# A recommender tower (cross layers and MLP) on one core: layer 1 in two pieces around the replicas, other places for the stores

## Chip, cores, metric

One core of a Trainium2 chip. The metric is the device time of one execution in microseconds (us); lower is better.

## What is computed

The batch has 512 samples, each with 24 ids. Every id fetches a row of 16 floats from its own table. Three cross layers follow, then a small MLP. Cut to what matters:

```python
e = jnp.stack([tbl_0[ids[:, 0]], ..., tbl_23[ids[:, 23]]], axis=1)   # 512 x 24 x 16
Xk = X0 = e
for W in (W0, W1, W2):                       # (24*24, 64), (24*64, 64), (24*64, 64)
    Wr = W.reshape(24, Xk.shape[1], 64)
    Xk = jnp.einsum('bfd,bhd,fho->bod', X0, Xk, Wr)
    outs.append(Xk.sum(axis=2))
h = jnp.concatenate(outs + [dense_ctx], axis=1)     # 512 x 208
h = jnp.maximum(h @ W_top1 + b_top1, 0.0)
h = jnp.maximum(h @ W_top2 + b_top2, 0.0)
y = h @ W_top3
```

So a layer multiplies each of the 24 fields with each row of the layer before, element by element in b and d, and mixes the products with a matrix.

## The kernel before, in words

The batch is cut into 19 units: units 0 to 5 have 16 samples, units 6 to 18 have 32 (`SIZES`). The five engines each run their own program over the units and meet at semaphores. Order on an engine is the order of its code; nothing is scheduled by a tool.

**The supply line.** GpSimd gathers rows (L207 to 211): 3 indirect DMAs in a small unit, 6 in a large one, in unit order without a pause. When all gathers of a unit have landed in `emb`, ScalarE's queue stores it to `x0_rows` in HBM in two DMAs, `store` (L139): the three thirds i of the fields (L147), and the first third once more (L148). ScalarE itself waits for the gathers (L143), with all that stands behind. When the store has landed, SyncE's queue loads the unit (L152 to 183): for each third i one tile by column v (`by_v`, into `rx`) and one by row u (`by_u`, into `ax`), each replicated over the partitions by the source's access pattern, and `x0i` for the outer sums. The order is by_v(0), by_v(1), by_u(0), by_u(1), by_u(2), by_v(2), x0i. `rx` has 4 buffers, `ax` 5.

**Layer 1.** VectorE multiplies `ax` by `rx` in one operation per unit (`layer1`, L215, L222), TensorE reduces the product with W0 into `x1_ps` (`main1`, L293), ScalarE copies it to `x1_sb` (`x1_copy`).

**Layer 2.** TensorE replicates X1 over the partitions into the PSUM tile `ring` (`replicate`, L304, matmuls at L312). VectorE multiplies `ring` by each third of `ax` (`layer2(u, i)`, L236, three operations), TensorE reduces with W1 into `x2_ps` (`main2(u, i)`, L324), ScalarE copies to `x2_sb` (`x2_copy`). There is one `ring`, so the replicas of unit u+1 wait for the third product of unit u.

**Layer 3** is computed as sums over outer products: TensorE turns X2 and x0 (`x2_by_column`, `x0_by_column`), ScalarE copies X2 (`x2t_copy`) and builds a block-diagonal tile `bd` with 8 operations (`bd_build`, L487), TensorE multiplies them (`outer_sums(u)`, L358), and ScalarE copies the result (`g_copy`). The MLP ends the program.

**Order within a unit.** On TensorE: main2(u-1, 2), main2(u, 0), outer_sums(u-2), main2(u, 1), main1(u+1), the two turns, replicate(u+1). On VectorE: layer2(u, 0), layer2(u, 1), layer1(u+1), layer2(u, 2), the sum of X1 (L267). `SWITCH` changes this: above it main1(u+1) stands ahead of main2(u, 0), and layer1(u+2) is done behind layer2(u, 2). At u = SWITCH VectorE does both layer 1 of u+1 and of u+2.

On ScalarE the code is as follows, and three tables say behind which step of unit u which unit is stored (in the kernel before, MID_STORES always stands ahead of the X1 copy of the small form):

```python
EARLY_STORES = {0: 3, 1: 4, 3: 6, 6: 9, 7: 10, 8: 11}
MID_STORES = {4: 7, 5: 8}
LATE_STORES = {1: 5, 8: 12, 9: 13, 10: 14, 11: 15, 12: 16, 13: 17, 14: 18}
```

Of the kernel before, what the change touches and what calls it, by code (L numbers as in the profile page):

```python
# [38 lines left out]
def dlrm_tower(nc, table, ids, dense_t, w0a, w0b, w1, w2, wt1a, wt1z, wt1d, bt1, wt2, bt2, wt3,  # L39
# [12 lines left out]
    with ExitStack() as ctx:  # L52
# [98 lines left out]
        def _(sp):
            def load(u):  # L152
# [5 lines left out]
                def by_v(i):  # L158
                    src = rows[i * U:i * U + V].rearrange("v (a n) -> v a n", a=1)
                    sp.dma_start(rx[:, u % RXB, i * m:(i + 1) * m],  # L160
                                 src.to_broadcast([V, U, m])).then_inc(rx_in[u % RXB], 16)

                def by_u(i):
                    src = rows[i * U:(i + 1) * U].rearrange("(a u) n -> a u n", a=1)
                    sp.dma_start(ax[:, u % AXB, i * m:(i + 1) * m],
                                 src.to_broadcast([V, U, m])).then_inc(ax_in[u % AXB], 16)

                sp.wait_ge(stored[u], 16)
# [34 lines left out]
        def _(pool):  # L203
            pool.wait_ge(idx_ready, 1)
            for u in range(UNITS):
                first = STARTS[u] * F // 128
                for g in range(first, first + I * SIZES[u] // 16):  # L207
# [3 lines left out]
                    ).then_inc(gathered[u], 16)  # L211

        @block.vector
        def _(dve):
            def layer1(u):  # L215
                n = SIZES[u]
                m = n * I * D
                dve.wait_ge(rx_in[u % RXB], landed(u, RXB, I))
                dve.wait_ge(ax_in[u % AXB], landed(u, AXB, I))
                if u >= 2:  # L220
                    dve.wait_ge(l1_done, u - 1)
                nc.vector.tensor_tensor(z1[:, u % 2, :, 0:n * D],  # L222
                                        ax[:, u % AXB, 0:m].rearrange("p (i x) -> p i x", i=I),
                                        rx[:, u % RXB, 0:m].rearrange("p (i x) -> p i x", i=I),
                                        ALU.mult).then_inc(z1_done, 1)
# [376 lines left out]
```

## Time and profile before

| what | value |
|---|---|
| device time, 3 runs | 204.3, 207.37, 207.68 us, median 207.37 |
| the profiled execution | 202.43 us, span from first to last instruction 200.6 us |
| TensorE (PE) matmul busy | 177.6 us, 89% |
| VectorE (DVE) busy | 146.0 us, 73% |
| GpSimd (POOL) busy, gathers until 134 us | 101.9 us, 51% |
| ScalarE (ACT) busy | 67.5 us, 34% |
| granted TensorE clock | 1.000 of full speed |

How to read it: the time of an execution has 1.8 us more than the span. Shares are averages over the start (until about 20 us, when data first arrives), the small units (until about 54 us), the large ones, and the MLP (the last 24 us). Where an engine is idle the timeline gives the wait in brackets, with what ended it. Rows marked ACTq or SPq are DMA issues on ScalarE's and SyncE's queues; they show the issue, not the landing.

### The profile page before, as it was taken

What the parts mean: (1) busy time and instruction counts of PE and PEld (TensorE: products, weight loads), DVE (VectorE), ACT (ScalarE), POOL (GpSimd) and SP (SyncE); (2) the same over time, 40 slices, a digit from 0 to 9 for tenths busy, and PEclk for the clock granted to TensorE, in tenths of its full rate; (3) what the DMA queues carried; (4) which work ended last, traced back from release to release, by engine and by line L of the source; (5) the groups of instructions that cost most, each with busy time, mean ns of one, the idle gap of its engine ahead of it and who ended that gap; (6) DMA issues with size and microseconds to landing.
All of it is one profiled execution on the core that took longest, in us unless ns stands there. A gap on an engine that the chain in (4) does not pass through costs nothing.

```text
span 200.6 us, 4709 instructions
## 1 busy us (share of the span) xinstructions
PE 177.6 (89%) x1905; PEld 124.6 (62%) x1905; DVE 146.0 (73%) x111; ACT 67.5 (34%) x237; POOL 101.9 (51%) x100
## 2 busy tenths in 40 slices
PE   0098998898979898979999999999999998999995
PEld 0076777776655656646667666666767665676653
DVE  1003889786697979998999999999999978710212
ACT  3000224554314242152434516153452524430220
POOL 3777787777877787878787878750000000000000
PEclk9999999999999999999999999999999999999999
DMA  4367867686699598895995959685799000000000
GB/s 110 79 146 160 218 158 194 166 205 173 181 227 255 117 265 219 233 241 115 246 235 136 255 139 248 176 207 159 205 271 351 22 3 5 0 0 3 0 0 0
DMA packets 33991, 30.70 MB, mean 153 GB/s; under 512 B 14769, under 2 KB 23345, under 8 KB 33970
## 3 DMA queue, kind: packets, MB, share of 16 engines
q1 hardware_dynamic: 20562, 28.56, 50.0%
q0 software_dynamic: 3072, 0.79, 5.8%
q10 hardware_dynamic: 10336, 1.05, 4.2%
q8 instruction: 15, 0.25, 0.6%
q14 instruction: 6, 0.05, 0.1%
HBM read 29.34 MB, written 1.05 MB: 151 GB/s over the span
## 4 chain that ended last, share of the span: by engine, by line
PE 56%; POOL 17%; DMA 9%; issue 8%; DVE 5%; ACT 2%; SPq 1%; ACTq 0%; DVEq 0%
PE x_ps L324 27%; POOL emb L208 17%; PE x_ps L300 6%; PE ring L312 5%; PE ps L358 5%; DVE z L236 4%; DMA ax<-x_rows 4%; PE x_ps L417 3%; DMA x_rows<-emb 3%; PE ps L344 2%; DMA emb<-table,idx_sb 2%; PE ring L372 2%; ACT bd L487 2%; PE x_ps L436 2%; DMA ids_sb<-ids 1%
## 5 line engine op out<-in xcount | busy, mean ns | idle before, releaser
L236 DVE TENSOR_TENSOR z<-ring,ax 128x2048 f32<-128x2048 f32 (+1 forms) x57 | 108.6, 1947 | 16.0 <-PE ring L312 14.5
L208 POOL DMA_INDIRECT emb<-table,idx_sb x96 | 101.7, 1060 | 31.8 <-issue 28.9
L324 PE MATMUL x_ps<-z,w_sb 128*64 128x256 f32 (+1 forms) x912 | 94.6, 349 | 7.7 <-DVE z L236 4.0
L324 PEld LDWEIGHTS x_ps<-z,w_sb 128*64 128x64 f32 x912 | 59.3, 137 | 33.8 <-ACT x_sb L455 8.6
L487 ACT ACTIVATE bd<-ps,mask_sb 128x96 f32<-128x96 f32 (+1 forms) x152 | 36.9, 429 | 9.1 <-issue 9.1
L222 DVE TENSOR_TENSOR z<-ax,rx 128x1536 f32<-128x1536 f32 (+1 forms) x19 | 28.4, 1497 | 13.1 <-DMA rx<-x_rows 13.1
L455 ACT ACTIVATE x_sb<-x_ps 128x256 f32<-128x256 f32 (+1 forms) x38 | 13.6, 363 | 46.9 <-PE x_ps L300 38.6
L300 PE MATMUL x_ps<-z,w_sb 128*64 128x256 f32 (+1 forms) x228 | 24.2, 346 | 0.9 <-DVE z L222 0.9
L455 ACT ACTIVATE g_sb<-ps 128x416 f32<-128x416 f32 (+1 forms) x19 | 8.8, 463 | 41.0 <-PE ps L358 30.3
L312 PE MATMUL ring<-x_sb,sel_sb 32*128 32x256 f32 (+1 forms) x304 | 19.3, 367 | 1.8 <-ACT x_sb L455 1.1
L300 PEld LDWEIGHTS x_ps<-z,w_sb 128*64 128x64 f32 x228 | 15.3, 137 | 6.9 <-DVE z L222 1.9
L379 PE MATMUL ring<-sel_sb,eye_sb 128*128 128x256 f32 x20 | 6.8, 515 | 10.1 <-DMA x_rows<-emb 10.1
L312 PEld LDWEIGHTS ring<-x_sb,sel_sb 32*128 32x128 f32 x304 | 12.7, 184 | 4.7 <-ACT x_sb L455 2.7
L358 PE MATMUL ps<-bd,x2t 128*64 128x104 f32 x256 | 14.9, 253 | 0.5 <-ACT bd L487 0.5
L358 PEld LDWEIGHTS ps<-bd,x2t 128*64 128x64 f32 x256 | 13.5, 137 | 2.9 <-ACT bd L487 0.9
L379 PEld LDWEIGHTS ring<-sel_sb,eye_sb 128*128 128x128 f32 x20 | 5.3, 270 | 11.2 <-issue 10.1
L455 ACT ACTIVATE x2t<-ps 128x256 f32<-128x256 f32 (+1 forms) x19 | 6.6, 349 | 15.7 <-PE ps L344 15.7
L344 PE MATMUL ps<-eye_sb,x_sb 128*128 128x128 f32 x32 | 7.7, 306 | 0.0
L344 PEld LDWEIGHTS ps<-eye_sb,x_sb 128*128 128x128 f32 x32 | 3.4, 140 | 6.2 <-issue 6.1
L267 DVE TENSOR_REDUCE s<-x_sb 128x16 f32<-128x256 f32 (+1 forms) x19 | 7.0, 368 | 0.0
L417 PE MATMUL x_ps<-g_sb,w_sb 128*64 128x256 f32 x48 | 5.4, 381 | 0.0
L278 DVE COPY in_b<-x_ps 64x256 f32<-64x256 f32 x1 | 0.4, 427 | 6.5 <-PE x_ps L417 6.5
(43 smaller groups left out, 50.8 us busy)
## 6 DMA issues: line engine op xcount, KB each, us to landing
rx<-x_rows SPq DMA_DIRECT2D x39, 256.0 KB
ax<-x_rows SPq DMA_DIRECT2D x39, 256.0 KB
rx<-x_rows SPq DMA_DIRECT2D x18, 128.0 KB
ax<-x_rows SPq DMA_DIRECT2D x18, 128.0 KB
emb<-table,idx_sb POOLq DMA_INDIRECT x96, 2.7
w_sb<-w SPq DMA_DIRECT2D x2, 384.0 KB, 4.6
x_rows<-emb ACTq DMA_DIRECT2D x13, 48.0 KB, 5.3
x0i<-x_rows SPq DMA_DIRECT2D x13, 48.0 KB
```

Of the source, the lines that this page charges most:

```text
L208: nc.gpsimd.indirect_dma_start(out=emb[:, g, :], out_offset=None, in_=table[:, :], in_offset=bass.IndirectOffsetOnAxis(ap=idx_sb[:, g:g + ...
L222: nc.vector.tensor_tensor(z1[:, u % 2, :, 0:n * D], ax[:, u % AXB, 0:m].rearrange("p (i x) -> p i x", i=I), rx[:, u % RXB, 0:m].rearrange( ...
L236: nc.vector.tensor_tensor(z2[:, u % 2, i, 0:J * n * D].rearrange("p (j s n) -> p j s n", j=J, s=2), right[:, :, :, 0:n // 2 * D], left, AL ...
L300: mm = nc.tensor.matmul(x1_ps[s * H:(s + 1) * H, 0:ns], w0_sb[:, i], z1[:, u % 2, i, s * ns:(s + 1) * ns], start=(i == 0), stop=(i == I - 1))
L312: mm = nc.tensor.matmul(ring[:, t, jj * NS:jj * NS + ns], sel_sb[at, jj], x1_sb[at, u % 2, 0:ns], start=True, stop=True)
L324: mm = nc.tensor.matmul(x2_ps[s * H:(s + 1) * H, 0:ns], w1_sb[:, i, j], z2[:, u % 2, i, at], start=(i == 0 and j == 0), stop=(i == I - 1 a ...
L344: tp = nc.tensor.transpose(ps6[:, g * 128:(g + 1) * 128], x2_sb[:, g * 128:(g + 1) * 128], eye_sb[:])
L358: mm = nc.tensor.matmul(ps7[c * H:(c + 1) * H, q * GC:(q + 1) * GC], x2t[:, g, s * H:(s + 1) * H], bd[:, u % 2, q, c].rearrange("p k b -> ...
L379: nc.tensor.matmul(ring[:, k % 4, 0:256], eye_sb[:], sel_sb[:].rearrange("p j n -> p (j n)"), start=True, stop=True)
L417: mm = nc.tensor.matmul(bank[c * H:(c + 1) * H, 0:HALF], w2_sb[:, k], g_sb[:, k, c * HALF:(c + 1) * HALF], start=(k == 0), stop=(k == FH - 1))
L455: return nc.scalar.activation(dst, src, ACT.Copy)
L487: cp = nc.scalar.activation(bd[:, u % 2, 0:q, :, 0:FH, b], src, ACT.Copy, scale=mask_sb[:, b:b + 1])
```

## The change

- `AHEAD`: layer 1 of units 1 to 6, 9 and 10 is done in two operations. The first third (i = 0) is multiplied at the end of the unit two before, ahead of the sum of X1, the other two thirds where the whole stood. Each piece has semaphores of its own: `rx_first_in`, `ax_first_in` for third 0, `rx_in`, `ax_in` for the rest.
- SyncE's order of loads is now by_v(0), by_u(0), by_u(1), by_v(1), by_u(2), by_v(2), x0i.
- Units 0 to 2 (`TWO_STEP`) are stored in two steps: thirds 0 and 1 when their gathers have landed, then the copy of third 0, then third 2. SyncE starts loading behind the first step, and waits for the second ahead of by_v(1). Other units are stored as before.
- The stores stand elsewhere: in most units behind the X2 copy (EARLY_STORES), unit 6 behind X1 copy 4, unit 9 behind the g copy of unit 4. LATE_STORES is gone.
- In units 2 to 5 the outer sums and their copy stand ahead of main2(u, 0).
- SWITCH is 9 (it was 8), and WARM is 8 (it was 10): two dummy matmuls fewer.

```diff
-SWITCH = 8
-WARM = 10
+SWITCH = 9
+WARM = 8
 WARM_2 = 3
-FIRST_STORES = 3
-EARLY_STORES = {0: 3, 1: 4, 3: 6, 6: 9, 7: 10, 8: 11}
-MID_STORES = {4: 7, 5: 8}
...
+AHEAD = (1, 2, 3, 4, 5, 6, 9, 10)
+TWO_STEP = 3
+SUMS_FIRST = SMALL
+EARLY_STORES = {0: 3, 1: 4, 2: 5, 5: 7, 6: 8, 7: 10, 8: 11, 9: 12, 10: 13, 11: 14, 12: 15, 13: 16, 14: 17, 15: 18}
+MID_STORES = {3: 6, 6: 9}
...
+        def store_in_two(eng, u):
+
+            dst, src = stored_rows(u)
+            eng.wait_ge(gathered_front[u], 16 * 2 * (SIZES[u] // BO))
+            eng.dma_start(dst[:, 0:2], src[:, 0:2]).then_inc(stored_front[u], 16)
+            store_again(eng, u)
+            eng.wait_ge(gathered_back[u], 16 * (SIZES[u] // BO))
+            eng.dma_start(dst[:, 2], src[:, 2]).then_inc(stored_back[u], 16)
...
-                sp.wait_ge(stored[u], 16)
+                sp.wait_ge(stored_front[u], 16)
                 if u >= RXB:
                     sp.wait_ge(z1_done, u - RXB + 1)
                 by_v(0)
-                by_v(1)
                 if u >= AXB:
                     sp.wait_ge(z2_done, products(u - AXB, I - 1))
-                for i in range(I):
-                    by_u(i)
+                by_u(0)
+                by_u(1)
+                if u < TWO_STEP:
+                    sp.wait_ge(stored_back[u], 16)
+                by_v(1)
+                by_u(2)
                 sp.wait_ge(stored_again[u], 16)
                 by_v(2)
...
             layer1(0)
+            if 1 in AHEAD:
+                layer1(1, 0, 1)
             for u in range(UNITS):
                 n = SIZES[u]
                 layer2(u, 0)
                 layer2(u, 1)
                 if u <= SWITCH:
-                    layer1(u + 1)
+                    layer1(u + 1, 1 if u + 1 in AHEAD else 0, I)
                 layer2(u, 2)
                 if SWITCH <= u < LAST - 1:
                     layer1(u + 2)
+                elif u + 2 in AHEAD:
+                    layer1(u + 2, 0, 1)
...
-            pe.wait_ge(stored[0], 16)
+            pe.wait_ge(stored_back[0], 16)
...
+                if 2 <= u < SUMS_FIRST:
+                    outer_sums(u - 2)
                 main2(u, 0)
-                if u >= 2:
+                if u >= max(2, SUMS_FIRST):
                     outer_sums(u - 2)
...
-            for u in range(FIRST_STORES):
-                store(act, u)
+            store_in_two(act, 0)
+            store_in_two(act, 1)
             x1_copy(0)
+            store_in_two(act, 2)
             for u in range(UNITS):
                 if u >= 1:
                     x2_copy(u - 1)
+                if 2 <= u < SUMS_FIRST:
+                    g_copy(u - 2)
                 if u in EARLY_STORES:
                     store(act, EARLY_STORES[u])
                 if SWITCH < u < LAST:
                     x1_copy(u + 1)
-                if u >= 2:
+                if u >= max(2, SUMS_FIRST):
                     g_copy(u - 2)
-                if u in MID_STORES:
+                if u >= SMALL and u in MID_STORES:
                     store(act, MID_STORES[u])
                 if u <= SWITCH:
                     x1_copy(u + 1)
+                if u < SMALL and u in MID_STORES:
+                    store(act, MID_STORES[u])
                 if u >= 1:
                     x2t_copy(u - 1)
-                if u in LATE_STORES:
-                    store(act, LATE_STORES[u])
                 bd_build(u)
```

Three places of the new order. The first is VectorE from the start to the end of unit 0 (`z1<-ax,rx` is layer 1, `z2<-ring,ax` a product of layer 2, `s1<-x1_sb` the sum of X1), before:

```order
L222 TENSOR_TENSOR z1<-ax,rx 128x3x256 [waits ax_in_0,rx_in_0]
L236 TENSOR_TENSOR z2<-ring,ax 128x1024 [waits rep_done]
L236 TENSOR_TENSOR z2<-ring,ax 128x1024
L222 TENSOR_TENSOR z1<-ax,rx 128x3x256 [waits ax_in_1,rx_in_1]
L236 TENSOR_TENSOR z2<-ring,ax 128x1024
L267 TENSOR_REDUCE s1<-x1_sb 128x8 [waits x1_copied]
```

and after:

```order
L254 TENSOR_TENSOR z1<-ax,rx 128x3x256 [waits rx_in_0,ax_in_0,ax_first_in_0,rx_first_in_0]
L254 TENSOR_TENSOR z1<-ax,rx 128x256 [waits ax_first_in_1,rx_first_in_1]
L270 TENSOR_TENSOR z2<-ring,ax 128x1024 [waits rep_done]
L270 TENSOR_TENSOR z2<-ring,ax 128x1024
L254 TENSOR_TENSOR z1<-ax,rx 128x2x256 [waits ax_in_1,rx_in_1]
L270 TENSOR_TENSOR z2<-ring,ax 128x1024
L254 TENSOR_TENSOR z1<-ax,rx 128x256 [waits l1_done,ax_first_in_2,rx_first_in_2]
L305 TENSOR_REDUCE s1<-x1_sb 128x8 [waits x1_copied]
```

The first third of unit 1 has moved ahead of the products of unit 0, and that of unit 2 stands at the end of unit 0, ahead of the sum, with waits for two transfers only.

The second is ScalarE in unit 3, with store 6 (`x2_sb<-x2_ps` is the X2 copy of unit 2, `g_sb<-ps7` the g copy of unit 1, `x1_sb<-x1_ps` the X1 copy of unit 4). Before:

```order
L455 ACTIVATE x2_sb<-x2_ps 128x128 [waits x2_turned,l2_done]
L147 DMA x0_rows<-emb 128x3x32 [waits gathered_6]
L148 DMA x0_rows<-emb 128x32
L455 ACTIVATE g_sb<-ps7 128x2x13x8 [waits g_done]
L455 ACTIVATE x1_sb<-x1_ps 128x128 [waits s1_done,rep_done,l1_done]
L455 ACTIVATE x2t<-ps6 128x128 [waits g_done,x2_turned]
```

and after:

```order
L495 ACTIVATE x2_sb<-x2_ps 128x128 [waits x2_turned,l2_done]
L495 ACTIVATE g_sb<-ps7 128x2x13x8 [waits g_done]
L495 ACTIVATE x1_sb<-x1_ps 128x128 [waits s1_done,rep_done,l1_done]
L171 DMA x0_rows<-emb 128x3x32 [waits gathered_back_6,gathered_front_6]
L155 DMA x0_rows<-emb 128x32
L495 ACTIVATE x2t<-ps6 128x128 [waits g_done,x2_turned]
```

Store 6 has moved from behind the X2 copy to behind the X1 copy, past the g copy.

The third is ScalarE from the turned X2 of unit 7 on, in unit 8 (`x2t<-ps` is that copy, `bd<-ps,mask_sb` the building of bd of unit 8, `x_sb<-x_ps` the X2 copy of unit 8). Before:

```order
L455 ACTIVATE x2t<-ps 128x256 [waits g_done,x2_turned]
L147 DMA x_rows<-emb 128x3x32 [waits gathered_12]
L148 DMA x_rows<-emb 128x32
L487 ACTIVATE bd<-ps,mask_sb 128x8x12 [waits g_done,x0_turned]
L487 ACTIVATE bd<-ps,mask_sb 128x8x12 x7
L455 ACTIVATE x_sb<-x_ps 128x256 [waits x2_turned,l2_done]
```

and after:

```order
L495 ACTIVATE x2t<-ps 128x256 [waits g_done,x2_turned]
L527 ACTIVATE bd<-ps,mask_sb 128x8x12 [waits g_done,x0_turned]
L527 ACTIVATE bd<-ps,mask_sb 128x8x12 x7
L495 ACTIVATE x_sb<-x_ps 128x256 [waits x2_turned,l2_done]
L171 DMA x_rows<-emb 128x3x32 [waits gathered_back_12,gathered_front_12]
L155 DMA x_rows<-emb 128x32
```

Store 12 has moved from ahead of bd to behind the X2 copy; the stores of units 13 to 18 move in the same way.

## Rows read from the trace of the kernel before

**Rows 1.** Timeline of 0 to 20 us: start, us, engine, line, operation, out<-in, count
```profile
4.63 0.94 POOL L208 DMA_INDIRECT emb<-table,idx_sb  x1 [0.30 <-issue]
5.88 0.95 POOL L208 DMA_INDIRECT emb<-table,idx_sb  x1 [0.30 <-issue]
...
8.30 0.39 ACTq L147 DMA_DIRECT2D x_rows<-emb  x1
...
10.00 1.25 SPq L160 DMA_DIRECT2D rx<-x_rows  x2
```

**Rows 2.** Timeline of TensorE, 14 to 92 us: replicas (L312) and waits of units 1 to 3
```profile
23.99 0.73 PE L312 MATMUL ring<-x_sb,sel_sb 32*128 32x128 f32 x16 [0.19 <-ACT x_sb L455]
...
28.12 0.82 PE L300 MATMUL x_ps<-z,w_sb 128*64 128x128 f32 x12
...
29.32 0.73 PE L312 MATMUL ring<-x_sb,sel_sb 32*128 32x128 f32 x16
...
32.07 1.09 PE L324 MATMUL x_ps<-z,w_sb 128*64 128x128 f32 x16 [1.00 <-ACT x_sb L455]
...
35.43 0.73 PE L312 MATMUL ring<-x_sb,sel_sb 32*128 32x128 f32 x16
```

**Rows 3.** Units 6, 7, 8: stores, first loads, layer 1; replicas 6; DMA share
```profile
37.24 0.38 ACTq L147 DMA_DIRECT2D x_rows<-emb  x1
...
45.92 0.38 ACTq L147 DMA_DIRECT2D x_rows<-emb  x1
...
52.70 0.38 ACTq L147 DMA_DIRECT2D x_rows<-emb  x1
...
40.02 1.16 SPq L160 DMA_DIRECT2D rx<-x_rows  x2
...
49.72 2.30 SPq L160 DMA_DIRECT2D rx<-x_rows  x2
...
57.79 1.16 SPq L160 DMA_DIRECT2D rx<-x_rows  x2
...
50.35 1.75 DVE L222 TENSOR_TENSOR z<-ax,rx 128x1536 f32<-128x1536 f32 x1
...
59.80 1.75 DVE L222 TENSOR_TENSOR z<-ax,rx 128x1536 f32<-128x1536 f32 x1
...
69.51 1.75 DVE L222 TENSOR_TENSOR z<-ax,rx 128x1536 f32<-128x1536 f32 x1
...
54.18 1.15 PE L312 MATMUL ring<-x_sb,sel_sb 32*128 32x256 f32 x16
...
49.00:50.00 1.00, 0.58 (x12) 0.58 (x12) 1.00 (x2) 0.28 (x1) 0.77 (x1) 1.00 0.15 13
```

**Rows 4.** Timeline of TensorE and ScalarE around unit 8
```profile
73.60 1.15 PE L312 MATMUL ring<-x_sb,sel_sb 32*128 32x256 f32 x16 [0.26 <-DVE z L236]
...
83.40 1.15 PE L312 MATMUL ring<-x_sb,sel_sb 32*128 32x256 f32 x16
...
86.83 2.06 ACT L487 ACTIVATE bd<-ps,mask_sb 128x96 f32<-128x96 f32 x8 [3.12 <-issue]
```

**Rows 5.** The chain that ended last, in order of time: start, us, what
```profile
94.00 1.07 PE ring L312 x16
...
102.86 1.07 PE ring L312 x16
```

**Rows 6.** The tile view of rx: durations of layer 1, ns min/median/max
```profile
L222 DVE TENSOR_TENSOR z<-ax,rx x19: 947/1747/1759, 16.4 to 155.2; 128x1536 f32<-128x1536 f32 x13, 128x768 f32<-128x768 f32 x6
```

**Rows 7.** Timeline around unit 14: its store, loads and layer 1; the products of unit 11
```profile
102.82 0.38 ACTq L147 DMA_DIRECT2D x_rows<-emb  x1
...
108.40 1.16 SPq L160 DMA_DIRECT2D rx<-x_rows  x2
...
119.48 1.75 DVE L222 TENSOR_TENSOR z<-ax,rx 128x1536 f32<-128x1536 f32 x1
...
104.01 6.69 DVE L236 TENSOR_TENSOR z<-ring,ax 128x2048 f32<-128x2048 f32 x3 [0.18 <-PE ring L312]
```

More of the change, by code:

```diff
@@ L107, in dlrm_tower @@
         idx_ready = sem("idx_ready")
-        gathered = [sem("gathered_%d" % u) for u in range(UNITS)]
-        stored = [sem("stored_%d" % u) for u in range(UNITS)]
+        gathered_front = [sem("gathered_front_%d" % u) for u in range(UNITS)]
+        gathered_back = [sem("gathered_back_%d" % u) for u in range(UNITS)]
+        stored_front = [sem("stored_front_%d" % u) for u in range(UNITS)]
+        stored_back = [sem("stored_back_%d" % u) for u in range(TWO_STEP)]
         stored_again = [sem("stored_again_%d" % u) for u in range(UNITS)]
+        ax_first_in = [sem("ax_first_in_%d" % b) for b in range(AXB)]
+        rx_first_in = [sem("rx_first_in_%d" % b) for b in range(RXB)]
         ax_in = [sem("ax_in_%d" % b) for b in range(AXB)]
@@ L159, in by_v @@
                     src = rows[i * U:i * U + V].rearrange("v (a n) -> v a n", a=1)
[L160 to L161 removed]
+                    dma = sp.dma_start(rx[:, u % RXB, i * m:(i + 1) * m], src.to_broadcast([V, U, m]))
+                    dma.then_inc(rx_in[u % RXB] if i > 0 else rx_first_in[u % RXB], 16)
                 def by_u(i):
                     src = rows[i * U:(i + 1) * U].rearrange("(a u) n -> a u n", a=1)
[L165 to L168 removed]
+                    dma = sp.dma_start(ax[:, u % AXB, i * m:(i + 1) * m], src.to_broadcast([V, U, m]))
+                    dma.then_inc(ax_in[u % AXB] if i > 0 else ax_first_in[u % AXB], 16)
+                sp.wait_ge(stored_front[u], 16)
                 if u >= RXB:
@@ L206, in _ @@
                 first = STARTS[u] * F // 128
-                for g in range(first, first + I * SIZES[u] // 16):
+                back = first + 2 * (SIZES[u] // BO)
+                for g in range(first, first + I * (SIZES[u] // BO)):
                     nc.gpsimd.indirect_dma_start(
@@ L210, in _, with layer1 @@
                         in_offset=bass.IndirectOffsetOnAxis(ap=idx_sb[:, g:g + 1], axis=0),
-                    ).then_inc(gathered[u], 16)
+                    ).then_inc(gathered_front[u] if g < back else gathered_back[u], 16)
         @block.vector
         def _(dve):
[L215 to L219, printed above, removed]
-                if u >= 2:
[L221 to L225, printed above, removed]
+            def layer1(u, first=0, end=I):
+                m = SIZES[u] * D
+                if first == 0:
+                    dve.wait_ge(rx_first_in[u % RXB], landed(u, RXB, 1))
+                    dve.wait_ge(ax_first_in[u % AXB], landed(u, AXB, 1))
+                    if u >= 2:
+                        dve.wait_ge(l1_done, u - 1)
+                if end == I:
+                    dve.wait_ge(rx_in[u % RXB], landed(u, RXB, I - 1))
+                    dve.wait_ge(ax_in[u % AXB], landed(u, AXB, I - 1))
+                tt = nc.vector.tensor_tensor(
+                    z1[:, u % 2, first:end, 0:m],
+                    ax[:, u % AXB, first * m:end * m].rearrange("p (i x) -> p i x", i=end - first),
+                    rx[:, u % RXB, first * m:end * m].rearrange("p (i x) -> p i x", i=end - first), ALU.mult)
+                if end == I:
+                    tt.then_inc(z1_done, 1)
             def layer2(u, i):
```

16 lines of the change are left out of this document (10 added, 6 removed).

## The prediction, made before the changed kernel ran

> **What bounds the kernel now.** I read the page first (busy shares and the table of 40 slices), then the timeline engine by engine, and after that the tile view of the layer-1 operands. From 84 us on TensorE never rests: a unit of 32 samples takes 102.86 - 94.00 = 8.86 us [rows 5], which is the sum of its matmuls, and VectorE finishes each unit's products a little early. Nothing in the change shortens that stage. Before it the time is made by loops that run through several engines, and by a supply line: gather (GpSimd), store (ScalarE's queue), loads (SyncE's queue), first product of layer 1 (VectorE, L222). I call R(u) the start of the replica matmuls (L312) of unit u; it is the beat of the program. R(1) 23.99, R(2) 29.32, R(3) 35.43 [rows 2], R(6) 54.18 [rows 3], R(8) 73.60, R(9) 83.40 [rows 4], R(10) 94.00, R(11) 102.86 [rows 5]. A time saved early is worth something only if it still stands at R(11).
>
> **The start: -1.25 us.** The first store is issued at 8.30, after three gathers, and the first load at 10.00 [rows 1]: 1.70 later. Gathers start 1.25 apart (4.63, 5.88 [rows 1]), so two gathers have landed at about 7.05. The front store goes out then, the first load at 8.75. Of unit 0 the second x operand (by_v(1)) and the last (by_u(2)) wait for the back store, issued at 8.30 as before and landed by about 10.2, when SyncE, at 0.63 us a load, has just issued three: no wait. The price is one more store issue on ScalarE's queue per unit 0 to 2 (0.4 to 0.6 us each), which nothing waits for there. The dummy matmuls start as before, on the back store, and are two fewer, so they end before main1(0). R(0) and R(1) come 1.25 earlier: R(1) = 22.74. (From unit 5 on SyncE's wait for the products of unit u-5 stands ahead of one more load, by_v(1); those products are done four beats before, so it costs nothing.) Bounds: 0 (the loads lag their issues anyway) to -1.5.
>
> **Small units: the split of layer 1 gives nothing, the stores and outer sums do.** One L222 of 768 elements a partition takes 0.95, of 1536 1.75 (smallest and median in [rows 6]), so 0.15 is fixed and 256, 512, 1024 elements cost 0.42, 0.68, 1.22. The split takes 0.27 to 0.53 out of the stretch between the two halves of a unit's products. But main1(2) starts at 28.12 without any idle time noted [rows 2]: it queued behind main2(1,1), not behind layer 1. The loop is replicas, two layer-2 products, main2(u,1), main1(u+1), copy, replicas: 29.32 - 23.99 = 5.33 [rows 2], and layer 1 lies beside it. What the small units do lose is in the next beat, 35.43 - 29.32 = 6.11: main2(2,0) starts at 32.07 after 1.00 of waiting for the X2 copy [rows 2], as ScalarE had issued store 5 and built bd before it. That store now stands behind the copy, and the outer sums fill the wait. So units 1 to 4 beat at 5.33. I add 0.3 for unit 2, whose front store now stands behind the first X1 copy and lands about 0.5 later, and 0.1 for unit 3: R(2) 28.4, R(3) 33.85, R(4) 39.2, R(5) 44.55. Against the old pace that is 2 to 3 us won by unit 5.
>
> **Units 6 to 8: where it is given back.** The second order listing above shows store 6 behind X1 copy 4, which is issued just ahead of R(4): 38.9, against 37.24 before [rows 3], though its gathers land no later. Landing took 40.02 - 37.24 = 2.78, and the loads were over by about 49.1, as the DMA share of 49 to 50 is 0.15 [rows 3]: 9.05 after the first was issued. The same sums give the first load of unit 6 at 41.7 and all loads at 50.75. Layer 1 of unit 6 is wanted in the middle of unit 5, at 44.55 + 3.1 = 47.6, and its first piece even before R(5). So VectorE waits, in order, first for the first two transfers (to about 46.1), then for the rest to 50.75. From there the second piece 1.22, main1(6) 1.5, copy 0.4 and hand-overs 0.1: R(6) = 54.0, against 54.18. The lead is gone.
>
> Unit 7: store 7 now waits for the copy of X2 and for g: R(5) + 2.55 = 47.1, against 45.92; landing 49.72 - 45.92 = 3.8; loads at most 59.80 - 49.72 = 10.1, about 9.2 by unit 6 [rows 3]. Layer 1 of unit 7 starts at 47.1 + 3.8 + 9.2 = 60.1, against 59.80. Unit 7 and unit 8 are not split, so the next layer 1 is wanted 69.51 - 59.80 = 9.71 later [rows 3]: 69.8. Store 8 goes behind X2 copy 5, R(6) + 2.3 = 56.3, against 52.70. If it lands in 4.3 (between unit 7's 3.8 and 57.79 - 52.70 = 5.1 [rows 3]) and its loads take 9.1, they are there at 69.7, in time; with 5.1 and 9.9 they come at 71.3, 1.5 late. I take the first, since store 9 no longer lies alone in the middle of those loads. R(8) = 73.60 + 0.3 = 73.9.
>
> **Units 8 to 10: SWITCH 9 and the freed ScalarE.** Unit 8 beats at 83.40 - 73.60 = 9.80 [rows 4], a chain through TensorE in which main1 stands last; the split doesn't shorten it. With SWITCH 9 unit 9 takes this form too: 9.80. Before, unit 9 took 94.00 - 83.40 = 10.60, that is 1.74 over a full unit: bd of unit 8 was built only at 86.83, after 3.12 of waiting behind store 12 [rows 4], and X2 copy 8 came after it. Store 12 now stands behind X2 copy 8 (third order listing), so this stall goes. R(9) 83.7, R(10) 93.5. Unit 10 carries the change of form, two layer-1 operations around one unit, most of which TensorE's own work hides: 8.95. R(11) = 102.45, against 102.86: -0.4.
>
> **From unit 11 on.** The stores of units 13 to 18 move from R to about R + 3.4 (behind the X2 copy). Store 14 went out at 102.82, the loads were issued at 108.40, layer 1 used them at 119.48 [rows 7]. With 9.1 of loading they were ready at 117.5, 2.0 early; 3.4 later they are 1.4 late. The cover: the three products of unit 11 end at 104.01 + 6.69 = 110.70 and R(12) is 102.86 + 8.86 = 111.72 [rows 5, 7], so VectorE may slip 1.02 before TensorE notices, once, not per unit, since its own work of a unit is shorter than 8.86. Left: 0 to 0.4; I take 0.1. A wait for a gather on ScalarE now has X1 copy and g behind it, neither needed for 4 us.
>
> The tail (MLP) is untouched. **Sum:** -0.4 + 0.1 = -0.3 on a span of 200.6 and a profiled execution of 202.43, so 202.1. The median of the runs shown, 207.37, lies 4.9 above that execution; the same difference gives 207.1.
>
> **A rule weighed against a row.** The change puts 8 more operations with two SBUF inputs on VectorE. The 19 L222 last 947/1747/1759 ns [rows 6] beside a GpSimd that gathers three quarters of that time: the longest is 12 ns over the median, so none was held up by a gather, and I charge 0. The Trainium skill (SBUF — State Buffer, "SBUF: two separate sides") says that the port pair that both engines share is an exclusive lock, and whichever starts first keeps it for its whole instruction. By that rule the new pieces could each sit out a gather. The trace shows no sign of it for VectorE.
>
> **Rivals.**
> 1. The lead of the small units is kept. For it speaks that R(6) would be R(5) + 6.3 = 50.9 if the loads came in time, and ScalarE's order alone makes store 6 late. Then 9.7 a unit to R(8) 70.3, 9.80 twice, 8.95: R(11) 98.9, -4.0, time 203.1 (2.1% faster). Against it: loads of unit 7 hang on their own gathers, and 59.80 was hardly later than their landing.
> 2. Slower: the late stores decide from unit 12 on. If landing takes 5.6 (108.40 - 102.82) and the loads the full 119.48 - 108.40 = 11.1 [rows 7], the way from R(u-3) by store 3.4, landing 5.6, loads 11.1, layer 1 and sum 2.0, three products 6.7, hand-over 0.15 to R(u) is 28.95, against 3 x 8.86 = 26.6: 0.8 a unit, over 7 units 5.5. Time 212.6. It decides once landing and loads together pass 14.4; unit 6 took 11.8. Against: in rows only one bound is that long.
> 3. VectorE's new pieces are held up by gathers: on average a third of 0.95 [rows 1], 8 times, 2.5, of which some 0.6 in gaps. Time 209.0. Against it stand the equal durations of L222; the rule of the skill cited above would speak for it.
> 4. The change doesn't do what it says: the first pieces find no data and split nothing. That is my forecast for unit 6, and for all units it gives 207.4 to 208.
>
> **How the numbers follow.** Forecast 0.56, rival 1 0.17, rival 2 0.12, rival 3 0.04, rival 4 or a mixture 0.11. 2% (4.1 us) is about what a measurement of this kernel can tell from no change. Faster by that: rival 1, 0.17. Slower: rival 2 and a bit of the mixture, 0.14. The rest 0.69. The forecast's own range is 205.3 (start and unit 8 at their good ends, loads a little quicker) to 209.5 (unit 8 1.5 late, 0.4 later on); to leave out no more than 2 in 10 I go to 202.7 and 211.0.
>
> **What would show it.** First layer-1 operation about 1.2 earlier than before; R(1) near 22.7; beats of 5.33 to 5.5 up to R(5) near 44.6; then VectorE idle on loads ahead of both pieces of unit 6, 1.5 us each, and R(6) near 54; layer 1 of unit 7 waits for loads near 60; unit 9 at 9.8 with no idle on ScalarE's bd; R(11) near 102.5; layer 1 from unit 12 on starting 0 to 1.4 later within its beat. Wrong if R(6) is below 52 and R(8) below 72 (rival 1), or if the beats after R(11) exceed 9.2 (rival 2).

## The result, and the profile after

| kernel | median | lowest to highest | ratio to the kernel before (95%) | profiled execution, span |
|---|---|---|---|---|
| before | 207.02 us, 20 runs | 202.57 to 208.69 | | 202.43, 200.6 |
| changed | 206.03 us, 20 runs | 204.75 to 208.8 | 1.0103 (1.0070 to 1.0137) | 206.17, 204.3 |

The ratio compares only the executions within 1.5% of the fastest of the same kernel (18 of the 20 of the changed kernel, but 6 of the 20 of the kernel before, which has many long ones); the medians, over all executions, point the other way, 0.5% faster. The changed kernel is thus 1.0% slower than the kernel before at its best, never as quick as that (lowest 204.75 against 202.57), and has a narrower spread. The forecast was 207.1, 0.3 below before. Measured again later (e13 below), the changed kernel gave 1.0071 (1.0030 to 1.0112).

The page of the changed kernel, parts 1 and 4 (busy shares; the chain that ended last), and behind them part 4 of the kernel before:

```profile
PE 178.1 (87%) x1901; PEld 125.1 (61%) x1901; DVE 147.0 (72%) x119; ACT 67.4 (33%) x237; POOL 100.0 (49%) x100
...
PE 53%; DMA 19%; SPq 9%; issue 7%; DVE 7%; ACT 3%; ACTq 1%; POOL 1%; DVEq 0%
...
PE 56%; POOL 17%; DMA 9%; issue 8%; DVE 5%; ACT 2%; SPq 1%; ACTq 0%; DVEq 0%
```

No engine is busy for over 1 us more than before; the chain now runs through DMA and SyncE's queue for over a quarter of the span, where it was a tenth. VectorE's waits say where (view of waits: engine, line <- released by: us in total, times, longest; the last line is that of the kernel before):

```profile
DVE z L254 <- DMA rx<-x_rows: 18.1, 8, 11.1
...
DVE z L254 <- issue: 3.3, 2, 2.5
...
DVE z L222 <- DMA rx<-x_rows: 13.1, 3, 12.4
```

Before, it was 13.1 us in 3 waits, 12.4 of it at the start. Here 11.1 is the start, and 7.0 us in seven further waits for loads.

The beats of the program (starts R of the replica matmuls, from TensorE's timelines; L312 before, L350 after) and the time to the next. The timeline has 93.93 and 102.79 for units 10 and 11 of the kernel before, where the chain in [rows 5] has 94.00 and 102.86:

```
unit    before R, beat    changed R, beat   forecast R
 1       23.99   5.33      22.82   6.24      22.74
 2       29.32   6.11      29.06   5.45      28.4
 3       35.43   5.76      34.51   5.34      33.85
 4       41.19   6.10      39.85   6.62      39.2
 5       47.29   6.89      46.47   8.22      44.55
 6       54.18   9.72      54.69  11.14      54.0
 7       63.90   9.70      65.83  10.45
 8       73.60   9.80      76.28   9.80      73.9
 9       83.40  10.53      86.08   9.81      83.7
10       93.93   8.86      95.89   8.87      93.5
11      102.79   8.87     104.76   8.86     102.45
12      111.66   8.87     113.62   9.13
13      120.53   8.86     122.75   9.64
14      129.39   9.12     132.39   9.87
15      138.51   8.87     142.26   8.86
18      165.11            168.86
```

The lead is 1.2 at unit 1; at unit 8 it is a lag of 2.68; units 9 and 10 return 0.7; units 12 to 14 cost another 1.8. The rows of the changed kernel that answer to [rows 1] and [rows 3]: stores, first loads, layer 1.

```profile
7.21 0.39 ACTq L161 DMA_DIRECT2D x_rows<-emb  x1
...
8.84 0.61 SPq L184 DMA_DIRECT2D rx<-x_rows  x1
...
15.20 0.96 DVE L254 TENSOR_TENSOR z<-ax,rx 128x768 f32<-128x768 f32 x1 [11.06 <-DMA rx<-x_rows]
...
39.58 0.41 ACTq L171 DMA_DIRECT2D x_rows<-emb  x1
40.01 1.09 ACTq L155 DMA_DIRECT2D x_rows<-emb  x1
...
42.55 0.51 SPq L184 DMA_DIRECT2D rx<-x_rows  x1
...
43.10 0.58 PE L396 MATMUL ps<-bd,x2t 128*64 128x104 f32 x8 [1.51 <-ACT bd L527]
...
47.18 0.75 DVE L254 TENSOR_TENSOR z<-ax,rx 128x512 f32<-128x512 f32 x1 [2.45 <-issue]
...
51.41 1.22 DVE L254 TENSOR_TENSOR z<-ax,rx 128x1024 f32<-128x1024 f32 x1 [1.01 <-DMA rx<-x_rows]
...
49.00 0.38 ACTq L171 DMA_DIRECT2D x_rows<-emb  x1
...
52.30 0.51 SPq L184 DMA_DIRECT2D rx<-x_rows  x1
...
61.73 1.76 DVE L254 TENSOR_TENSOR z<-ax,rx 128x1536 f32<-128x1536 f32 x1 [1.34 <-DMA rx<-x_rows]
...
56.96 0.38 ACTq L171 DMA_DIRECT2D x_rows<-emb  x1
...
61.69 0.52 SPq L184 DMA_DIRECT2D rx<-x_rows  x1
...
72.18 1.76 DVE L254 TENSOR_TENSOR z<-ax,rx 128x1536 f32<-128x1536 f32 x1 [0.66 <-DMA rx<-x_rows]
```

Read it in pairs: store 6 goes out at 39.58 (37.24 before), and VectorE stands 2.45 us ahead of the first piece of unit 6 (the profile names no releaser there; that it is a load is read from the order of the waits) and 1.01 ahead of the second, for a load. Store 7 is 3.1 later than before, store 8 4.3, their first loads 2.6 and 3.9. A row that I had not looked for stands among them: the outer sums at 43.10 waited 1.51 for bd.

From unit 12 on, against [rows 7], the changed kernel has:

```profile
113.55 1.76 DVE L254 TENSOR_TENSOR z<-ax,rx 128x1536 f32<-128x1536 f32 x1 [0.89 <-DMA rx<-x_rows]
...
123.18 1.76 DVE L254 TENSOR_TENSOR z<-ax,rx 128x1536 f32<-128x1536 f32 x1 [0.96 <-DMA rx<-x_rows]
...
133.05 1.76 DVE L254 TENSOR_TENSOR z<-ax,rx 128x1536 f32<-128x1536 f32 x1 [1.19 <-DMA rx<-x_rows]
...
107.89 0.38 ACTq L171 DMA_DIRECT2D x_rows<-emb  x1
...
113.77 0.52 SPq L184 DMA_DIRECT2D rx<-x_rows  x1
```

Store 14 at 107.89 is R(11) + 3.1, its loads are issued 5.9 later, and layer 1 of unit 14 starts 9.4 after that, having waited 0.96.

### The profile page after: what moved, and what is told of

It is laid out like the page before. It is cut to its first block, busy times and chain, and to the rows that moved or that the text cites. A ratio compares the mean times of both kernels' runs of the same rounds, so it can differ in the third digit from the quotient of the medians.

```text
span 204.3 us, 4747 instructions
## 1 busy us (share of the span) xinstructions
PE 178.1 (87%) x1901; PEld 125.1 (61%) x1901; DVE 147.0 (72%) x119; ACT 67.4 (33%) x237; POOL 100.0 (49%) x100
## 4 chain that ended last, share of the span: by engine, by line
PE 53%; DMA 19%; SPq 9%; issue 7%; DVE 7%; ACT 3%; ACTq 1%; POOL 1%; DVEq 0%
PE x_ps L362 23%; DMA rx<-x_rows 7%; DMA x_rows<-emb 7%; PE x_ps L338 6%; DVE z L270 5%; PE ring L350 5%; PE ps L396 5%; SPq L189 5%; SPq L184 4%; DMA ax<-x_rows 3%; ACT bd L527 3%; PE x_ps L457 3%; PE ps L382 2%; PE ring L410 2%; PE x_ps L476 2%
## 5 line engine op out<-in xcount | busy, mean ns | idle before, releaser
L236 POOL DMA_INDIRECT emb<-table,idx_sb x96 | 99.8, 1039 | 31.8 <-issue 29.0
L362 PEld LDWEIGHTS x_ps<-z,w_sb 128*64 128x64 f32 x912 | 60.6, 137 | 31.4 <-issue 9.9
L254 DVE TENSOR_TENSOR z<-ax,rx 128x1536 f32<-128x1536 f32 (+4 forms) x27 | 29.8, 1103 | 22.3 <-DMA rx<-x_rows 18.1
L338 PEld LDWEIGHTS x_ps<-z,w_sb 128*64 128x64 f32 x228 | 15.3, 137 | 10.7 <-DVE z L254 5.8
L350 PE MATMUL ring<-x_sb,sel_sb 32*128 32x256 f32 (+1 forms) x304 | 19.3, 367 | 1.4 <-DVE z L270 0.8
L350 PEld LDWEIGHTS ring<-x_sb,sel_sb 32*128 32x128 f32 x304 | 12.7, 184 | 4.3 <-ACT x_sb L495 2.7
L417 PE MATMUL ring<-sel_sb,eye_sb 128*128 128x256 f32 x16 | 5.4, 510 | 10.1 <-DMA x_rows<-emb 10.1
L417 PEld LDWEIGHTS ring<-sel_sb,eye_sb 128*128 128x128 f32 x16 | 4.2, 269 | 10.9 <-issue 10.1
```

The costliest lines, as they stand in the source:

```text
L236: nc.gpsimd.indirect_dma_start(out=emb[:, g, :], out_offset=None, in_=table[:, :], in_offset=bass.IndirectOffsetOnAxis(ap=idx_sb[:, g:g + ...
L254: tt = nc.vector.tensor_tensor(z1[:, u % 2, first:end, 0:m], ax[:, u % AXB, first * m:end * m].rearrange("p (i x) -> p i x", i=end - first ...
L338: mm = nc.tensor.matmul(x1_ps[s * H:(s + 1) * H, 0:ns], w0_sb[:, i], z1[:, u % 2, i, s * ns:(s + 1) * ns], start=(i == 0), stop=(i == I - 1))
L350: mm = nc.tensor.matmul(ring[:, t, jj * NS:jj * NS + ns], sel_sb[at, jj], x1_sb[at, u % 2, 0:ns], start=True, stop=True)
L362: mm = nc.tensor.matmul(x2_ps[s * H:(s + 1) * H, 0:ns], w1_sb[:, i, j], z2[:, u % 2, i, at], start=(i == 0 and j == 0), stop=(i == I - 1 a ...
```

## The experiments

Each table below gives the median of 12 or 13 executions, the ratio to the kernel before on the same chip, taken as above, and R of one profiled execution, so a difference of R rests on single executions. In the edits, lines of code that only read the tables are left out.

### The late stores, each group put back

**e1: store 6 alone.**

```diff
-EARLY_STORES = {0: 3, 1: 4, 2: 5, 5: 7, ...
-MID_STORES = {3: 6, 6: 9}
+EARLY_STORES = {0: 3, 1: 4, 2: 5, 3: 6, 5: 7, ...
+MID_STORES = {6: 9}
```

> The changed kernel with store 6 alone put back behind X2 copy 2 (unit 3). Theory A (each of units 6, 7, 8 hangs on its own store, whose place behind a later step makes its loads late): replicas of unit 6 at about 52.5 instead of 54.69, but store 7 still at about 49.0 and its loads at 61.7, so replicas of unit 7 stay near 65.8 and the time falls by 0 to 0.5 us. Rival B (unit 6 alone is the bottleneck and the rest follows it): replicas of units 6, 7 and 8 all about 2 us earlier, time 2 us lower.

**e2: stores 6 to 9 where they were.**

```diff
-EARLY_STORES = {0: 3, 1: 4, 2: 5, 5: 7, 6: 8, 7: 10, ...
-MID_STORES = {3: 6, 6: 9}
+EARLY_STORES = {0: 3, 1: 4, 2: 5, 3: 6, 6: 9, 7: 10, ...
+MID_STORES = {4: 7, 5: 8}
...
-                if u >= SMALL and u in MID_STORES:
+                if u in MID_STORES:
```

Stores 7 and 8 stand ahead of the X1 copy again, as in the kernel before.

> The changed kernel with stores 6, 7, 8 and 9 back at their places in the kernel before (behind X2 copy 2, g copy 2, g copy 3, X2 copy 5). Theory A: first loads of unit 7 near 49.5 instead of 52.30, of unit 8 near 57.5 instead of 61.69; replicas of unit 8 at 73.0 to 73.8 instead of 76.28; time 2.0 to 3.0 us lower than the changed kernel. Rival B' (the transfers themselves are the limit, so an earlier store only waits longer): replicas of unit 8 no earlier than 75.5, time within 0.7 us of the changed kernel.

**e4: stores 13 to 18 where they were.**

```diff
-EARLY_STORES = {..., 9: 12, 10: 13, 11: 14, 12: 15, 13: 16, 14: 17, 15: 18}
+EARLY_STORES = {..., 9: 12}
+LATE_STORES = {9: 13, 10: 14, 11: 15, 12: 16, 13: 17, 14: 18}
```

> The changed kernel with stores 13 to 18 back behind the copy of turned X2 (about 3.4 us earlier in their unit); all else as changed. Theory A: the three beats of units 12, 13, 14 (9.13, 9.64, 9.87) return to 8.87 to 9.1, time 1.3 to 2.0 us lower. Rival C (those beats are long from slow transfers, whatever the store's place): beats stay over 9.5, time the same within 0.5 us.

**e3: the kernel before, with stores 12 to 18 behind the X2 copy.**

```diff
-EARLY_STORES = {0: 3, 1: 4, 3: 6, 6: 9, 7: 10, 8: 11}
-LATE_STORES = {1: 5, 8: 12, 9: 13, 10: 14, 11: 15, 12: 16, 13: 17, 14: 18}
+EARLY_STORES = {0: 3, 1: 4, 3: 6, 6: 9, 7: 10, 8: 11, 9: 12, 10: 13, 11: 14, 12: 15, 13: 16, 14: 17, 15: 18}
+LATE_STORES = {1: 5}
```

> The kernel before with only stores 12 to 18 moved behind the X2 copy as in the change. Theory A: unit 9 falls from 10.53 to about 9.0 to 9.3 since bd of unit 8 no longer waits, and units 12 to 16 lose 1 to 2 us on loads: time 0.5 lower to 0.5 higher than before. Rival D (the wait for store 12 was not what made unit 9 long): unit 9 stays above 10, time 1 to 2 us higher.

| run | median (before 206.34) | ratio (95%) | R(5) | R(6) | R(8) | R(10) | R(12) | R(15) | R(18) |
|---|---|---|---|---|---|---|---|---|---|
| changed | | | 46.47 | 54.69 | 76.28 | 95.89 | 113.62 | 142.26 | 168.86 |
| e1 | 203.72 | 1.0022 (0.9979 to 1.0065) | 44.63 | 52.55 | 75.16 | 94.76 | 112.50 | 139.82 | 166.57 |
| e2 | 202.42 | 0.9962 (0.9925 to 0.9998) | 45.92 | 53.21 | 72.63 | 92.27 | 111.24 | 138.30 | 164.90 |
| e4 | 204.37 | 1.0079 (1.0040 to 1.0118) | 45.91 | 53.97 | 75.25 | 94.86 | 112.59 | 139.19 | 165.79 |
| e3 | 202.50 | 0.9954 (0.9906 to 1.0001) | 47.30 | 54.17 | 73.59 | 92.26 | 110.27 | 138.08 | 165.09 |

e1 has replicas of unit 6 at 52.55, as theory A had it, and unit 8 only 1.1 earlier; rival B (all follows unit 6) falls. Its time fell by more than the 0 to 0.5 us expected: the profiled execution by 2.3 (203.89 against 206.17). One part is R(5), 44.63 against 46.47: without the 1.5 us of store issues ahead of it bd is ready, and the outer sums no longer wait. Another 1.3 came between R(12) and R(15) (27.32 against 28.64), where e1 changed nothing. That store is thus late for its own unit and also in the way of bd.

e2 decides units 7 and 8. With the stores back, their first loads are issued earlier and unit 8 is reached 3.65 us earlier (expected 2.5 to 3.3); the ratio, 0.9962, lies clear of the changed kernel's 1.0103 and 1.0071. Timelines of e2, ScalarE's and SyncE's queues:

```profile
44.54 0.38 ACTq L171 DMA_DIRECT2D x_rows<-emb  x1
...
49.26 0.51 SPq L184 DMA_DIRECT2D rx<-x_rows  x1
...
51.70 0.38 ACTq L171 DMA_DIRECT2D x_rows<-emb  x1
...
56.66 0.52 SPq L184 DMA_DIRECT2D rx<-x_rows  x1
```

Store 7 at 44.54 instead of 49.00 gives its first load at 49.26 instead of 52.30, and store 8 at 51.70 instead of 56.96 gives 56.66 instead of 61.69. B' (the transfers are the limit) falls. The other profiles bear this out, though single executions vary by as much. With stores 7 and 8 behind the X2 copy (changed, e13, e1, e4) R(8) is 75.16 to 76.28. Of the 13 profiles with them at their old places eleven have it between 72.63 and 74.25, and two, e5 and e9, at 75.17 and 76.75, with a late store 9 (below).

e4 took the beats of units 12 to 14 from 9.13, 9.64, 9.87 back to 8.87, 8.86, 8.87: from R(12) to R(15) 26.60 instead of 28.64. C falls: every profile with stores 13 on at their old places has 26.6 to 26.9 there. But the size is that of one execution. With the late stores the same three beats took 27.50 in e13, 27.32 in e1, 27.06 in e2, 27.81 in e3 and 26.60 in e14. And e4's ratio, 1.0079, lies between the changed kernel's 1.0071 and 1.0103, so a gain in time from putting these stores back is not shown. e3 brings the other side: in the kernel before, unit 9 goes from 10.53 to 8.87 once bd of unit 8 stands ahead of store 12, and the late stores then cost 0.27 at unit 10, 1.20 at unit 13 and 0.40 at unit 17, so R(18) is the same. That store 12 is the whole of the 1.66 is not shown: with it ahead of bd unit 9 also took 9.86 and 9.20 (b1 and b2, the kernel before once more), 8.86 (e5) and 8.99 (e7). But its median is 3.8 us lower than that of before, with a highest of 205.24 against 209.62. That was not expected of a change that moved nothing in R(18), and led to the last group of runs.

### The parts that were meant to win

**e5: two-step stores, the new order of loads and WARM 8 alone; e7: the split alone.** Both take the changed kernel's code with the tables of before (and layer 1 whole, or units 0 to 2 stored whole), SWITCH 8, and the outer sums behind main2(u, 0).

```diff
-AHEAD = (1, 2, 3, 4, 5, 6, 9, 10)      (e5 only)
+AHEAD = ()
-TWO_STEP = 3                           (e7 only)
+TWO_STEP = 0
-SUMS_FIRST = SMALL                     (both)
+SUMS_FIRST = 0
-WARM = 8                               (e7 only)
+WARM = 10
```

> The kernel before with only the two-step stores of units 0 to 2, the new order of loads and WARM 8 (layer 1 whole, stores, outer sums and SWITCH as before). Theory A (the lead of the small units is lost where unit 6 to 8 wait for gather, store and loads, and what stands early is not kept): first layer-1 operation 1.2 us earlier, but replicas of unit 8 at most 0.5 us earlier than 73.60; time within 0.5 us of before. Rival E (a start saved is saved to the end): replicas of unit 8 at about 72.4, time 1.2 us lower.

> The kernel before with only the split of layer 1 (units 1 to 6, 9, 10) and the new order of loads, SWITCH 8. Theory A: small beats stay 5.33 where ScalarE is not late, since main1 queues behind main2(u,1); unit 5 gains at most 0.5; time within 0.5 us of before. Rival F (layer 1 is on the small units' path): each small beat 0.25 shorter, unit 5 0.5, together 1.5 us lower.

**e9: the kernel before with store 12 alone behind X2 copy 8** (9: 12 added to EARLY_STORES, 8: 12 taken from LATE_STORES).

> The kernel before with only store 12 moved behind X2 copy 8. Theory A: the wait of bd of unit 8 goes, unit 9 beats at 8.9 to 9.0 instead of 10.53, later beats as before: time 1.3 to 1.7 us lower in the profile, and the times spread less, since the wait for the gathers of unit 12 varied from run to run. Rival D: unit 9 stays long, time unchanged, and the spread too.

**e8: the changed kernel with both groups of stores back.**

```diff
+EARLY_STORES = {0: 3, 1: 4, 2: 5, 3: 6, 6: 9, 7: 10, 8: 11, 9: 12}
+MID_STORES = {4: 7, 5: 8}
+LATE_STORES = {9: 13, 10: 14, 11: 15, 12: 16, 13: 17, 14: 18}
```

> The changed kernel with both groups of stores back: 6 to 9 as in the kernel before, 13 to 18 behind the copy of turned X2; store 12 stays behind X2 copy 8. Theory A: both repairs add up, replicas of unit 8 at 72.6 to 73, of unit 10 near 92.3, beats after that 8.87 with at most one long one: replicas of unit 18 at 163.3 to 164.3, time 200.3 to 201.5 profiled, 4.5 to 5.5 us under the changed kernel. Rival G (gathers set the pace, so what is saved at 6 to 9 comes back as waits at 12 to 15): replicas of unit 18 at 165 or later, 202.2 or more.

**e10, e11, e12: e8 without the split (AHEAD = ()), without the two-step stores (TWO_STEP = 0, WARM = 10), without the outer sums first (SUMS_FIRST = 0).**

> The version with all stores on time (two-step start, sums first, stores 6 to 9 and 13 to 18 at their old places) with layer 1 whole in every unit. Theory A: layer 1 is not on the path of the small units, and from unit 7 on gather, store and loads set the time: within 0.4 us of the version with the split. Rival F (the split pays once its data is there): 1 us or more slower.

> The version with all stores on time, but units 0 to 2 stored whole and WARM 10. Theory A: first layer-1 operation 1.2 us later, replicas of unit 8 at most 0.5 us later, time within 0.5 us. Rival E (the start is saved to the end): 1.2 us slower.

> The version with all stores on time, but the outer sums and their copy behind main2(u, 0) in the small units too. Theory A: each small beat from unit 2 on 0.1 to 0.3 longer, partly given back at unit 6 and 7: time 0 to 0.5 us higher.

| run | median (before) | ratio (95%) | R(0) | R(5) | R(6) | R(8) | R(10) | longest beat | R(18) |
|---|---|---|---|---|---|---|---|---|---|
| e5 | 205.29 (206.37) | 1.0115 (1.0047 to 1.0184) | 17.68 | 46.71 | 54.34 | 75.17 | 93.83 | 14.67, unit 10 | 170.56 |
| e7 | 206.04 (206.37) | 1.0057 (0.9977 to 1.0138) | 18.78 | 46.67 | 53.73 | 73.61 | 92.81 | 12.46, unit 10 | 167.33 |
| e9 | 202.89 (206.37) | 1.0002 (0.9943 to 1.0060) | 18.83 | 48.07 | 54.93 | 76.75 | 96.05 | 11.03, unit 6 | 166.99 |
| e8 | 202.12 (206.37) | 0.9987 (0.9945 to 1.0029) | 18.29 | 46.18 | 53.71 | 73.89 | 93.50 | 10.48, unit 6 | 164.44 |
| e10 | 203.81 (205.62) | 0.9994 (0.9947 to 1.0041) | 18.15 | 45.84 | 53.23 | 73.52 | 93.12 | 13.17, unit 11 | 169.36 |
| e11 | 202.29 (205.62) | 0.9962 (0.9915 to 1.0009) | 18.63 | 46.40 | 53.03 | 73.63 | 93.27 | 10.88, unit 6 | 164.53 |
| e12 | 203.81 (205.62) | 0.9990 (0.9947 to 1.0032) | 18.00 | 46.33 | 54.84 | 74.25 | 93.86 | 14.07, unit 11 | 170.00 |

The start is real and worth nothing: in e5 R(0) comes 1.0 earlier than in before, R(6) 0.2 later, and against e8 the kernel without it, e11, reaches R(8) 0.3 earlier. Rival E falls. But e5 missed its own expectation of a time within 0.5 us of before: its ratio of 1.0115 lies clear of 1, and R(8) came at 75.17, 1.6 later. What in it costs 1.1% stays open; e11, the other test of the same parts, shows no such cost. The split: e7's small beats are 5.33 and 5.34 for units 0 and 1, as with layer 1 whole, and e10 without it reaches R(5) to R(10) no later than e8. Rival F falls for the small units. The outer sums first: R(5) within 0.2 with and without (46.18, 46.33), R(8) 0.4 apart, so in these profiles they give little where the stores are on time. e8's sum came out just outside what was expected: R(18) 164.44 (163.3 to 164.3), 201.76 profiled, 4.4 under the changed kernel (4.5 to 5.5), but R(8) at 73.89, 0.9 later than the 72.6 to 73 expected. Rival G (R(18) at 165 or later) falls, though by little. Its ratio to the kernel before is not clear of 1, though its median is 4 us lower.

e9 missed: unit 9 took 9.49, inside what the kernel before has by itself, unit 6 took 11.03, and the ratio is 1.0002. Up to unit 8 its code is that of the kernel before, so the late unit 6 is a difference between executions and not of the edit: store 9 went out at 64.30, against 60.28. e5 shows the same at unit 6, with these rows:

```profile
63.80 0.38 ACTq L172 DMA_DIRECT2D x_rows<-emb  x1
...
64.76 0.34 ACT L496 ACTIVATE g_sb<-ps 128x208 f32<-128x208 f32 x1 [7.93 <-issue]
```

That is store 9, issued at 63.80. Its last gather had ended on GpSimd at 58.09, ScalarE had stood 7.9 us, the store's two issues among them, and the X1 copy of unit 7 stood behind.

**e13: the changed kernel once more.**

> The changed kernel itself once more, on the same chip as the three versions above and beside the kernel before. Theory A: median 1 to 4 us above the versions with the stores on time, a narrow spread, replicas of unit 8 near 76 and at least two beats over 9.1 from unit 12 on. Rival H (what was seen in its first profile was one odd execution): replicas of unit 8 below 74.5 and beats of 8.87 throughout.

Median 204.79 (before 205.62), 204.12 to 206.86, ratio 1.0071. R(6) 54.37, R(8) 75.38, R(12) 112.72, R(18) 167.41, and beats of 9.67 at unit 13 and 9.46 at unit 17. So rival H falls; the first profile was no odd one, if somewhat long in units 12 to 14.

### Why the kernel before varies

**e14: e11 with every store from 12 on behind the X2 copy** (EARLY_STORES as in e8 and 10: 13, 11: 14, ..., 15: 18, no LATE_STORES).

> The version with stores 6 to 9 on time, all stores from 12 on behind the X2 copy, units 0 to 2 stored whole, WARM 10. Theory A: no bd waits for a gather, so no execution over 204.5; the late loads from unit 12 on cost 0 to 1 us in each: median 202 to 203. Rival J (the slow executions have another cause than ScalarE's wait for late gathers): some executions over 205 here too.

**b1, b2: the kernel before, unchanged, two further profiles.**

> The kernel before, unchanged, for a second profile. Theory A: where its time is over 205, one or two beats from unit 9 on are over 11 us, with bd of that unit built 3 us or more late behind a store that waited for its gathers; where the time is near 203, no such beat beside unit 9's. Rival J: beats all alike and the extra time spread over the span or in the tail.

> As the look before it: the kernel before, unchanged, once more, with the same two expectations.

b1 took 206.85 and b2 205.26, where the first profile had 202.43. Up to R(10) all three agree within 1.3 us (93.49, 92.72, 93.93 there). Then unit 10 takes 13.98 and 13.18, where it had taken 8.86, and every later beat is 8.87. b1, ScalarE and TensorE, with the last gather of unit 13:

```profile
91.61 0.94 POOL L208 DMA_INDIRECT emb<-table,idx_sb  x1 [0.30 <-issue]
...
97.86 0.38 ACTq L147 DMA_DIRECT2D x_rows<-emb  x1
98.27 0.51 ACTq L148 DMA_DIRECT2D x_rows<-emb  x1
98.88 2.05 ACT L487 ACTIVATE bd<-ps,mask_sb 128x96 f32<-128x96 f32 x8 [4.99 <-issue]
100.68 0.73 ACT L455 ACTIVATE x_sb<-x_ps 128x256 f32<-128x256 f32 x2
...
101.20 3.45 PE L324 MATMUL x_ps<-z,w_sb 128*64 128x256 f32 x16 [3.39 <-ACT x_sb L455]
104.48 0.88 PE L358 MATMUL ps<-bd,x2t 128*64 128x104 f32 x16
```

The gather ended on GpSimd at 92.55, and the store that waits for it went out at 97.86, 5.3 later. Behind it waited bd, behind bd the X2 copy, and behind that TensorE for 3.39. In the first profile of the kernel before, the same gather and store stand so:

```profile
90.09 0.94 POOL L208 DMA_INDIRECT emb<-table,idx_sb  x1 [0.30 <-issue]
...
93.95 0.38 ACTq L147 DMA_DIRECT2D x_rows<-emb  x1
```

The gather ended at 91.03, and the store went out 2.9 later, where its turn came on ScalarE. In b1, moreover, 16 matmuls of layer 2 took 3.45 after the wait; in the first profile such a group took 1.90 to 1.95. The windows of b1 say why (stretch, its length, busy time of PE, PEld, DVE, ACT, POOL, then the granted clock, DMA share, GB/s):

```profile
96.00:100.00 4.00, 1.80 (x18) 0.92 (x14) 4.00 (x3) 1.12 (x5) 3.09 (x4) 1.00 0.89 191
100.80:104.10 3.30, 2.90 (x14) 1.72 (x16) 2.91 (x3) 0.61 (x3) 2.89 (x2) 0.51 0.50 127
105.00:109.00 4.00, 4.00 (x48) 2.55 (x45) 0.32 (x1) 1.10 (x3) 3.09 (x4) 1.00 1.01 258
```

The granted clock fell to 0.51, the lower of the two levels (1.2 GHz), just as work came back, and was at 1.00 again from 105 on. So the wait costs 3.4 us and the clock behind it about 1.5 more, together 4.9 of the 13.98 - 8.87 = 5.1.

Profiles of e5, e7, e10 and e12, whose times were 207.88, 204.64, 206.67 and 207.29, show the same beat (unit 10, 10, 11, 11), behind store 13 or 14 at its place of before, ahead of bd. e12 as example:

```profile
107.01 0.38 ACTq L172 DMA_DIRECT2D x_rows<-emb  x1
...
108.03 2.06 ACT L528 ACTIVATE bd<-ps,mask_sb 128x96 f32<-128x96 f32 x8 [4.90 <-issue]
```

e14, with no store ahead of a bd from unit 8 on, had a median of 202.90, a ratio of 0.9965 (0.9927 to 1.0004) and a highest of 205.55 in 12 executions, where I had expected none over 204.5. None of its profiled beats from unit 7 on is above 9.81. Rival J (another cause than this wait) is out for the long executions that were profiled; that the wait is the cause of every one over 205 is not shown. e8, with stores 13 on ahead of bd, had none over 205 in 12 either, so the place of a store alone does not make an execution long; a late gather must come to it, and what makes a gather late was not tried.

## Why the prediction was wrong, step by step

- **The start.** Right in size: first load 8.84 (forecast 8.75), layer 1 at 15.20, R(1) 22.82 (22.74).
- **Small units.** Right that the split gives nothing, and the beat is 5.45 and 5.34 at units 2 and 3. Unit 2's late loads cost 0.9 instead of 0.3. One step was missing: with the outer sums ahead of main2(u, 0), bd of the unit before stands on TensorE's path, and the issue of store 6 (0.41 + 1.09 us, rows at 39.58 and 40.01 above) stands ahead of that bd. Unit 4 took 6.62 instead of 5.33. R(5) 46.47 instead of 44.55, a lead of 0.8 over the old pace where I had 2 to 3; e1, with that store away, has 44.63.
- **Unit 6.** The mechanism is as forecast: VectorE idle ahead of both pieces, R(6) 54.69 against 54.0. The lead is gone there.
- **Units 7 and 8: mis-sized.** Forecast +0.3 at R(8), measured +2.68. Store 7 was 1.9 later than I had it, as R(5) was, and layer 1 of unit 7 at 61.73 instead of 60.1. For unit 8 I took the good end of two bounds, 4.3 for landing and 9.1 for loading. Landing took 4.7, and from first load to layer 1 it was 10.5, near or past the other end (5.1 and 9.9), which I had priced at 1.5 us. That is 1.8 of the 2.4 by which layer 1 of unit 8 missed 69.8; the other 0.7 is store 8 itself, at 56.96 instead of 56.3. e2 gives 3.65 us at R(8) for putting the stores back.
- **Units 9 and 10.** Right: 9.80, 9.81, 8.87 from R(8) to R(11) against 9.80, 9.80, 8.95, and the wait of bd behind store 12 gone.
- **From unit 11 on: wrong step.** I gave 0.1, as VectorE may slip 1.02 "once, not per unit". The slip was not once. The late store of a unit is itself placed by the beat, so lateness goes round with store, landing, loads and products, and the loop that I priced under rival 2 had to be closed for the likely values too: 3.1 + 5.9 + 9.4 + 2.0 + 6.7 + 0.15 = 27.3 for three beats, against 26.6. My own likely values, landing 5.6 and loading 9.1, make 14.7, already past the 14.4 from which I had rival 2 decide. Measured 28.64 from R(12) to R(15), with beats of 9.64 and 9.87 past the 9.2 that I had named as the sign; e4 takes it to 26.60. So the likeliest case held a part of rival 2 in it. Of the two mis-sized terms this one is 1.8 less 0.1 in this profile; in the repeat, e13, the same three beats lost 0.9 and not 2.0.
- **The rule and the row.** In the changed kernel 27 layer-1 operations last 414/958/1760 ns, the longest as before ([rows 6]: 1759). So the split pieces were not held up by gathers, and rival 3 falls. The Trainium skill (SBUF — State Buffer, "SBUF: two separate sides") has the port pair that both engines share locked by whichever starts first; a wait of VectorE by it is not seen here.
- **A sum.** The time of rival 1 is 0.2 too low in its own terms: 202.43 - 4.0 + 4.9 = 203.3, which is 2.0% under 207.37. Its chance hung on that 2%.
- **The base.** I read one execution and took the median's distance from it as fixed. It is not: 202.43 was an execution of before in which gathers landed in time, and the runs above are a mixture. A change that moves a wait changes the mixture too, and so the medians say 0.5% faster and the comparison of short executions 1.0% slower.
